# A seven-layer graph network: count batches spread between dense tiles in layer 0, row waits by chunk, and two products moved ahead of a chunk

## What was changed

- In layer 0 a chunk's count batches are issued between its tiles instead of behind its last one: three batches in a chunk of eight tiles come after tile 3, after tile 6 and at the end.
- The conversion of the first strip's h to its high part stands ahead of ScalarE's work on the counts instead of behind the row stores; VectorE's low part of it and the first two edge one-hots move into the first half strip of layer 0 (chunks 3, 2 and 4).
- In the first unit of a layer each dense chunk waits only for the strips of rows that it reads; before, chunk 0 waited for all but the last, and chunk 6 for all.
- For the last strip of the first mean, hid moves from ahead of chunk 1 to ahead of chunk 0, and y from ahead of chunk 2 to ahead of chunk 1.
- The plan of gathers in layer 0 begins at 20 us instead of 8 and takes 1.47 us a gather instead of 1.335.

```diff
-                       5: at(4, sums=0, hid=1, y=3), 0: at(6, sums=0, hid=1, y=2)})
+                       5: at(4, sums=0, hid=1, y=3), 0: at(6, sums=0, hid=0, y=1)})
...
-    clock, begun, issued, used, plan = 0.0, 8.0 if layer == 0 else None, [], [], {}
+    pace = GATHER_US if layer else FIRST_GATHER_US
+    clock, begun, issued, used, plan = 0.0, 20.0 if layer == 0 else None, [], [], {}
...
@@ ScalarE
+            act.activation(h_hi, hT[:, 0:W], ACT.Copy).then_inc(s["h_hi_set"], 1)
+
             def m0_high(t):
...
             for t in range(BUILT[0] - M0_AT - M0_KEPT, STRIPS):
                 rows_store(t + 1, t, 0)
-            act.activation(h_hi, hT[:, 0:W], ACT.Copy).then_inc(s["h_hi_set"], 1)
...
@@ VectorE
             clear_rows()
-            edge_onehot(0)
-            edge_onehot(1)
...
-            h_low(0)
             kinds = (gru, gru, gru, gru, decode, mean1, mean2)
...
                     for n in batches_in(u, c, DVE_SHARE):
                         hot(n)
+                    if u == 0 and c in (2, 4):
+                        edge_onehot(c // 2 - 1)
+                    if u == 0 and c == 3:
+                        h_low(0)
...
@@ TensorE, first_dense
-                for t in range(2 * CUTS[c], min(2 * CUTS[c + 1], TILES)):
+                tiles = range(2 * CUTS[c], min(2 * CUTS[c + 1], TILES))
+                todo = list(batches_in(u, c, PE_SHARE))
+                share = len(todo)
+                for t in tiles:
                     q, r = divmod(t, 2)
+                    while todo and (t - tiles[0]) * share >= (share - len(todo) + 1) * len(tiles):
+                        batch(todo.pop(0))
...
+                for n in todo:
+                    batch(n)
 
             def dense(layer, n, c):
-                if n == 0 and c in (0, STRIPS - 1):
-                    pe.wait_ge(s["lo_set"], layer * STRIPS - (c == 0))
+                if n == 0:
+                    rows_of = range(2 * CUTS[c] // TPS, (min(2 * CUTS[c + 1], TILES) - 1) // TPS + 1)
+                    pe.wait_ge(s["lo_set"], max(q_of(layer - 1, strip) for strip in rows_of) + 1)
...
                         if layer == 0:
                             first_dense(n, c)
-                            for k in batches_in(n, c, PE_SHARE):
-                                batch(k)
```

More of the change, by code:

```diff
@@ L151, in gather_plan @@
                 i = len(used)
-                when = max(begun, issued[-1] + GATHER_US if issued else 0.0, used[i + 1 - SLOTS] if i >= SLOTS else 0.0) + GATHER_US
+                when = max(begun, issued[-1] + pace if issued else 0.0, used[i + 1 - SLOTS] if i >= SLOTS else 0.0) + pace
                 if when + LANDING_US > clock and (n, c) != (units(layer) - 1, STRIPS - 1):
                     break
-                issued += [when - GATHER_US, when]
+                issued += [when - pace, when]
                 chunks += [i, i + 1]
@@ L164 @@
 STAGE_US = {"gates0": 3.7, "gates1": 3.7, "rows": 1.8, "dec1": 1.6, "dec2": 1.8, "x1T": 1.8, "hid": 3.2, "y": 3.6, "mean": 1.8}
-DENSE_US, GATHER_US, LANDING_US, EDGE_US, BATCH_US = 0.765, 1.335, 10.0, 0.115, 0.55
+DENSE_US, GATHER_US, LANDING_US, EDGE_US, BATCH_US, FIRST_GATHER_US = 0.765, 1.335, 10.0, 0.115, 0.55, 1.47
 GATHERS = [gather_plan(layer) for layer in range(7)]
```

## The computation

```python
def step(h, w):                       # five times
    m = h @ w
    agg = segment_sum(m[src], dst)
    gi = agg @ gru_wih.T + gru_bih
    gh = h @ gru_whh.T + gru_bhh
    ...                               # r, z, n: a GRU cell
    return (1.0 - z) * n + z * h
x = layernorm(x + sigmoid(relu(relu(h) @ dec_w1.T + dec_b1) @ dec_w2.T + dec_b2))
def layer(h, W, b):                   # twice
    return relu((h + segment_sum(h[src], dst) / max(count, 1)) @ W + b)
x = layernorm(x + layer(layer(x, W1, b1), W2, b2))
```

## The kernel as it stood

| | |
|---|---|
| time, median of 3 (us) | 2290.5 (2288.28 to 2294.83) |
| the profiled execution's own time (us) | 2295.83 |
| its span (us) | 2292.7 |
| TensorE matmul busy (us) | 2121.4 (93%) |
| VectorE / ScalarE / GpSimd busy (us) | 840.2 / 498.6 / 1324.4 |
| mean granted TensorE clock | 0.97 of full speed |

### One profiled run, no edit

The page is one execution under the profiler, slowest core; times in us unless marked ns, Lnnn a source line. Parts: engine busy times, 40 slices in busy tenths (PEclk is TensorE's granted clock), DMA queues, the critical chain, the costliest instruction groups (busy, mean ns, idle before and its releaser), DMA issues.

```text
span 2292.7 us, 33472 instructions
## 1 busy us (share of the span) xinstructions
PE 2121.4 (93%) x13610; PEld 1330.8 (58%) x13610; DVE 840.2 (37%) x1635; ACT 498.6 (22%) x638; POOL 1324.4 (58%) x1285
## 2 busy tenths in 40 slices
PE   5589989899999999999999999999989999899993
PEld 2456656665666666666666665665655655455552
DVE  5867767643233422233222332333442101112241
ACT  4454545520112211112111121221231001000000
POOL 2077774006777167772577734777403777557773
PEclk8799999999999999999999999999999999999996
DMA  4335435255564655645455564665545665667752
GB/s 129 112 104 165 148 123 151 78 173 185 184 194 137 174 166 187 190 148 169 158 191 186 156 185 148 193 193 178 124 160 167 217 220 166 201 206 253 239 186 66
DMA packets 208269, 384.69 MB, mean 168 GB/s; under 512 B 33055, under 2 KB 146077, under 8 KB 207982
## 3 DMA queue, kind: packets, MB, share of 16 engines
q1 hardware_dynamic: 103606, 250.13, 33.1%
q0 software_dynamic: 41040, 84.20, 14.0%
q10 hardware_dynamic: 63464, 48.15, 6.7%
HBM read 314.93 MB, written 67.44 MB: 167 GB/s over the span
## 4 chain that ended last, share of the span: by engine, by line
PE 80%; DVE 7%; POOL 4%; DMA 4%; issue 3%; ACT 1%; ACTq 0%; POOLq 0%; DVEq 0%
PE banks L1417 50%; PE banks L1435 7%; POOL scratch L534 4%; PE banks L1516 4%; PE banks L1517 4%; PE banks L1518 4%; PE banks L1509 3%; PE banks L1510 3%; DMA scratch<-m_rows,idxT 3%; PE banks L1549 2%; PE banks L1384 2%; DVE arena L941 1%; PE banks L1592 1%; PE banks L1599 1%; PE banks L1609 1%
## 5 line engine op out<-in xcount | busy, mean ns | idle before, releaser
L534 POOL DMA_INDIRECT scratch<-m_rows,idxT x1260 | 1307.0, 1037 | 898.5 <-issue 468.4
L1417 PE MATMUL banks<-ring,arena 128*128 128x448 fp8e3 (+1 forms) x3234 | 640.2, 356 | 9.0 <-DVE arena L1132 9.0
L1417 PE MATMUL banks<-ring,parts 128*128 128x448 fp8e3 (+1 forms) x3234 | 639.4, 356 | 2.4 <-ACT arena L728 2.1
L1417 PEld LDWEIGHTS banks<-ring,arena 128*128 128x128 f16 x3234 | 312.6, 98 | 303.8 <-issue 12.7
L1417 PEld LDWEIGHTS banks<-ring,parts 128*128 128x128 f16 x3234 | 312.5, 98 | 295.7 <-issue 14.0
L1435 PE MATMUL banks<-ring,parts 128*128 128x448 fp8e3 (+1 forms) x1078 | 222.8, 357 | 2.1 <-DVE parts L993 2.1
L1509 PE MATMUL banks<-scratch 128*128 128x128 fp8e3 x1260 | 170.6, 221 | 39.8 <-DMA scratch<-m_rows,idxT 38.4
L588 ACT ACTIVATE ring<-banks 128x1000 int16<-128x1000 f32 x132 | 160.6, 1296 | 117.2 <-PE banks L1384 113.1
L1510 PE MATMUL banks<-scratch 128*128 128x128 fp8e3 x1260 | 170.7, 221 | 0.0
L1509 PEld LDWEIGHTS banks<-scratch 128*128 128x128 f16 x1260 | 123.7, 99 | 63.1 <-DMA scratch<-m_rows,idxT 43.1
L630 ACT ACTIVATE arena<-banks,c_gate 128x448 f32<-128x448 f32 x70 | 44.4, 634 | 531.3 <-PE banks L1518 531.3
(11 more groups left out here) (227 smaller groups left out, 1922.1 us busy)
## 6 DMA issues: line engine op xcount, KB each, us to landing
ring<-pair_counts SPq DMA_DIRECT2D x120, 896.0 KB, 4.7
ring<-pair_counts SPq DMA_DIRECT2D x90, 672.0 KB, 4.4
pair_counts<-ring SPq DMA_DIRECT2D x10, 2800.0 KB, 11.0
scratch<-m_rows,idxT POOLq DMA_INDIRECT x1260
scratch<-edge_hot SPq DMA_DIRECT2D x60, 288.0 KB
m_rows<-parts ACTq DMA_DIRECT2D x28, 448.0 KB
ring<-pair_counts SPq DMA_DIRECT2D x24, 512.0 KB, 4.1
m_rows<-arena ACTq DMA_DIRECT2D x21, 448.0 KB
```

The source lines that it names most:

```text
L534: pool.indirect_dma_start(edge_rows[:, n % SLOTS, :], None, rows_d[layer % 2], bass.IndirectOffsetOnAxis(ap=idxT[:, i:i + 1], axis=0), bou ...
L1417: return pe.matmul(psA[:, b, 0:width], m_rows[layer % 2][:, t, part, :], pair[:, b * H:b * H + width, r], start=t == part == 0, stop=t == ...
```

## Timing with the edit

Faster: a run takes 1.8% less time than it did.

The changed kernel takes 2251.4 us (2249.7 to 2253.3) against 2292.2 us on the same chips: a ratio of 0.9824, 95% interval 0.9806 to 0.9841, about 41 us less. The forecast of 2263 us had the direction right and its range, 2249 to 2277 us, holds the time near its lower end.

The account below looks back on a forecast made before the run. The prediction took the kernel as an in-order TensorE stream, 2121.4 of 2292.7 us busy, with gains at three of its gaps. Terms 23 + 1 + 3 = 27 us gave 2263 us, range 2249 to 2277.

Parts of the forecast that it names:

- predicted sum: Over the whole kernel: 23 us in layer 0, 1 at the decoder's end, 3 in layer 6, together 27 us less.
- 23 us in layer 0: Layer 0, TensorE's waits for VectorE's one-hots: nearly all of 8.7 us at the start plus 15 of the other 28.5.
- The start of layer 0: Start of layer 0: converting the first h ahead of row stores takes away nearly all of an 8.7 us wait.
- The spread's own size: Layer 0, count batches between tiles: 15 us of the other 28.5 us, in 24 waits for one-hots, go.
- the feared opposite: Layer 0: some 50 first batches each wait 0.3 us more, deferred work eats the start's gain: 2300 us; slower 0.02.
- Layers 1 to 3 keep the gain: Layers 1 to 3 are full, so the 23 us gained in layer 0 is kept.
- The decoder's end: Before dense chunk 0: waiting by chunk gives 1 us, as bank-freeing sums finish barely 1.2 us before the low rows.
- The first mean's last strip: Layer 6: hid pays about 2.5 us of idle, 6.05 us of chunk 1 go behind y: y and end 3 us earlier.

## Review

### Why the range held and the size was off

**The main cause.** Two things held layer 0 before, side by side: count batches for which VectorE's one-hots were not ready, and gathers that TensorE was told to consume before they had landed. The change removes both; without the new plan of the gathers all the rest of it was worth some 10 us, 5 of them in the later layers, and the plan alone 7 to 10. The plan before let TensorE count on a gather every 1.335 us from 8 us into the layer; GpSimd delivered one every 1.45 us from 114.86 us on, 19.8 us after the last low part of the first rows at 95.03 us. The changed plan says 20 us and 1.47 us. With the old plan put back alone the kernel took 2281.3 us instead of 2251.4; with only the batches put back behind the chunks, 2273.0; with the new plan alone in the kernel before, 2281.0 against 2288.0 beside it. The losses of the first two, 29.9 and 21.6 us, add up to more than the whole gain of 41, as two limits in parallel do. That the landings were the limit under the old plan is shown by that plan with half of layer 0's gathers left out: no wait for a gather is left, and the kernel takes 2255.2 us.

**Where the predicted sum went wrong.** The prediction expected 23 us in layer 0, all of it waits for one-hots; the traces have 38.2. Its total for those waits came out: they fell from 37.2 us (in 104 to 480 us, not 104 to 430 as was said) to 12.0, with 3.1 us of new waits for an eviction, so 22.1 us net. The step that failed was to leave the gathers out of layer 0: the sum has no term for their new plan, and gives no reason. TensorE's waits for them were only 6.7 us before, which hid what they could cost: once the one-hots were no longer late, waits for gathers rose to 18.4 us under the old plan. With the new plan they are zero. That the range held is in part luck: the same change without the new plan took 2281.3 us, outside it, so the 23 us forecast for the one-hots needed a part of the change that the prediction does not name. The 37.1 us by which layer 0's stretch shrank (403.32 to 366.24 us) are 22.1 us of waits for one-hots and the eviction, 6.7 for gathers, 1.9 for ScalarE and 6.5 us of TensorE's own busy time for the same 2779 products; the layer also began 1.1 us earlier.

**The busy time.** The forecast counted no change of it. The mean granted clock of layer 0 rose from 0.96 to 0.98 of full speed; the layer's windows before and after:

```profile
95.03:498.35 403.32, 355.47 (x2779) 240.62 (x2780) 267.87 (x510) 189.44 (x188) 207.02 (x180) 0.96 0.45 137
93.93:460.17 366.24, 348.99 (x2779) 236.21 (x2780) 268.39 (x510) 194.95 (x187) 207.66 (x180) 0.98 0.49 151
```

Behind the longest wait for a gather before, 4.9 us until 317.3 us, the granted clock was 0.50, the lower level of 1.2 GHz, until 321.9 us, and 1.00, the level of 2.4 GHz, from 322.4 us on. With the new plan alone in the kernel before, where the waits for gathers were gone and those for one-hots still 35.0 us, the busy time was 350.01 us: in these profiles most of the 6.5 us goes with the gathers. The Trainium skill, "TensorE: Matmul & The Clock Gate", Part 1, says that the throttled clock is the default and that activity releases it; by that rule, a stretch with fewer waits runs its products faster, and the trace agrees, 355.47 us of busy time against 348.99.

**The start of layer 0.** It was forecast that nearly all of an 8.7 us wait goes, by moving a conversion ahead of the row stores. This term was too large: a wait of 3.1 us took its place, so 5.6 us went, and with the move undone the kernel took 2254.7 us, only 3.3 us more. The chain shows what remained: the eviction of the first batches stands behind the same store issues, the last of them 4.55 us long, and TensorE waits 3.1 us for it.

**The spread's own size.** It was forecast that 15 us of the other 28.5 us of waits for one-hots go, if the batches stand between the tiles. With only the spread undone these waits are 28.7 us instead of 12.0, so it takes 16.7 us; a little more here made up for less at the start. The mechanism, a batch built while tiles run, was right, and the feared opposite, batches pulled forward that find VectorE later still, did not come: 25 waits became 10. But it needed gathers in time: under the old plan the seventh half strip's last chunk did not begin earlier (355.70 against 353.79 us).

**Layers 1 to 3 keep the gain.** Forecast and so measured: 38.2 us at the first rows of layer 1 and 38.3 at the same step of layer 4 (1361.87 to 1323.55 us).

**The decoder's end.** Waiting for rows by chunk was forecast to give 1 us, since the sums that free the banks still hold dense chunk 0. That is what it gave: the wait before that chunk is now put down to the sums' own line, 8.0 us long, where it was 9.0 us for the low rows. From the start of the decoder's last layer norm (the step of VectorE at L1220) to the chunk it is 9.75 us before and 8.84 after.

```profile
PE banks L1417 <- DVE arena L1132: 9.0, 1, 9.0
...
PE banks L1420 <- DVE gate_in L1095: 8.0, 1, 8.0
```

**The first mean's last strip.** With the products hid and y each moved a chunk ahead, y was forecast 3 us earlier. From the last landing of that layer's gathers to the end of y it is 21.9 us before and 19.5 us after, 2.4 us. Part was given back: TensorE now starts on hid from standstill, which takes 6.34 us instead of 3.01, while chunk 0 takes 6.05 instead of 7.97. The last gather follows y, as forecast. With both later edits undone, some 5 us were lost by the traces, where 4 were forecast; 0.9 and 2.4 us of it are seen at these two places, and where the rest arises stays open.

### What to carry to other kernels

A schedule fixed ahead of time, by a model of how fast transfers come, is itself a limit: take its constants from the trace (when the queue really starts, issue to issue). Here they were then set a little late, 20 and 1.47 us for 19.8 and 1.45 measured; other settings were not tried. When two limits take turns, a wait of a few microseconds can hide the second one, so ask how late its work ends (here, the last gather at 376 us) and not only how long anyone waited for it. Test such pairs by undoing each alone: losses that add up to more than the gain show it.

### What was not expected of the hardware

GpSimd's rate of gathers was not the same in all layers. At the end of layer 6 a gather of 128 rows was issued every 1.30 us (0.99 to 1.00 of record, 0.30 to the next), 1.33 us in the mean of that layer; in layer 0, where row stores and count traffic run beside it, the mean was 1.45 us, single records reaching 3.36 us. That this traffic is the cause no run shows. The rows landed 4.5 to 8.3 us after the issue on the chain. The Trainium skill, "Perfetto Trace Analysis", section "DMA Instruction — SWDGE (GPSIMD)", says that the end of such a record is the end of writing descriptors, not of moving data; the trace agrees, with records of about 1.0 us and landings several times as late.
